# A four-layer graph network on one core: a loop of three turns is written out

**Profile.** The page is one execution under the profiler, slowest core; times in us unless marked ns, Lnnn a source line. Parts: engine busy times, 40 slices in busy tenths (PEclk is TensorE's granted clock), DMA queues, the critical chain, the costliest instruction groups (busy, mean ns, idle before and its releaser), DMA issues.

```text
span 1199.7 us, 26460 instructions
## 1 busy us (share of the span) xinstructions
PE 1061.5 (88%) x7936; PEld 997.0 (83%) x7936; DVE 1044.0 (87%) x4504; ACT 846.6 (71%) x2153; POOL 744.0 (62%) x976
## 2 busy tenths in 40 slices
PE   3468999999999999999999999999999999999863
PEld 2358988898998888988998888899888899988752
DVE  3978899999999989989998998999999999998641
ACT  3236777777787777777877877777777777777652
POOL 2345666666766666767666666667666667666542
PEclk9989999999999999999999999999999999999995
DMA  7000001000000000000000000000000000000000
GB/s 232 17 19 19 19 18 28 28 28 22 8 27 27 27 27 27 27 27 0 27 27 27 27 27 27 27 6 21 27 27 27 27 28 19 18 11 10 10 10 18
DMA packets 40384, 32.09 MB, mean 27 GB/s; under 512 B 2528, under 2 KB 40032, under 8 KB 40160
## 3 DMA queue, kind: packets, MB, share of 16 engines
q1 hardware_dynamic: 39712, 30.55, 8.4%
q10 hardware_dynamic: 576, 0.52, 0.2%
HBM read 22.68 MB, written 8.39 MB: 26 GB/s over the span
## 4 chain that ended last, share of the span: by engine, by line
DVE 43%; PE 32%; issue 10%; POOL 7%; ACT 6%; DMA 1%; DVEq 0%; POOLq 0%; SPq 0%; ACTq 0%
PE bank_c L617 12%; PE bank_d L617 7%; DVE x L1182 5%; PE bank_a L617 5%; DVE p L1280 4%; DVE norm_stats L1168 4%; PE bank_b L617 3%; DVE z L1121 3%; POOL norm_rstd L434 3%; DVE att_neg_max L1143 3%; DVE att_neg L1137 2%; DVE bias L1273 2%; DVE att_p L1156 2%; DVE h_s L1298 2%; DVE conv_l L1229 2%
## 5 line engine op out<-in xcount | busy, mean ns | idle before, releaser
L494 POOL TENSOR_TENSOR h_l<-h_s,h_h 128x512 fp32r<-128x512 f32 x128 | 162.9, 1285 | 87.8 <-ACT h_h L980 87.8
L617 PE MATMUL bank_c<-p_t,proj 128*128 128x128 f32 x1024 | 142.2, 282 | 9.0 <-DVE h_s L1298 7.6
L617 PEld LDWEIGHTS bank_c<-p_t,proj 128*128 128x128 f32 x1024 | 123.7, 191 | 22.4 <-DVE h_s L1298 20.5
L955 ACT COPY proj<-bank_c 128x344 f32<-128x344 f32 x192 | 85.0, 443 | 78.6 <-PE bank_c L617 75.9
L434 POOL TENSOR_TENSOR norm_rstd<-norm_var_eps,half_c 128x2 f32<-128x2 f32 x160 | 121.8, 761 | 10.3
L488 POOL TENSOR_TENSOR p<-p,rsum 128x512 f32<-128x512 f32 x64 | 66.6, 1041 | 93.3 <-DVE rsum L1286 93.3
L1168 DVE BATCH_NORM_STATS2 norm_stats<-norm_y 128x6 f32<-128x256 f32 x320 | 119.7, 415 | 2.5
L1280 DVE SCALAR_TENSOR_TENSOR p<-e 128x128 f32<-128x128 f32 x256 | 92.4, 413 | 20.5 <-ACT e L962 20.5
L1182 DVE TENSOR_SCALAR x<-norm_y,norm_moments,norm_rstd 128x256 f32<-128x256 f32 x192 | 100.1, 561 | 11.3 <-POOL norm_rstd L434 11.3
L617 PE MATMUL bank_c<-wh_h,xt_l 128*128 128x344 f32 x384 | 100.9, 344 | 7.2 <-ACT proj L955 4.2
L961 ACT ACTIVATE e<-z,bias 128x128 f32<-128x128 f32 x256 | 100.6, 393 | 3.8 <-DVE bias L1273 1.7
(11 more groups left out here) (171 smaller groups left out, 3615.7 us busy)
## 6 DMA issues: line engine op xcount, KB each, us to landing
xt_s<-x_t_in_dram SPq DMA_DIRECT2D x64, 128.0 KB, 2.2
x<-x_in_dram SPq DMA_DIRECT2D x32, 256.0 KB, 3.1
out_dram<-result SPq DMA_DIRECT2D x32, 256.0 KB, 3.1
proj<-ah_in_dram SPq DMA_DIRECT2D x1, 1024.0 KB, 9.6
e<-wh_in_dram SPq DMA_DIRECT2D x4, 256.0 KB, 7.4
h_s<-wo_in_dram SPq DMA_DIRECT2D x1, 1024.0 KB, 8.0
p<-w_t_in_dram SPq DMA_DIRECT2D x1, 512.0 KB, 10.4
p_t<-ff_in_dram SPq DMA_DIRECT2D x2, 256.0 KB, 5.5
```

The costliest lines, as they stand in the source:

```text
L494: pool.tensor_tensor(h_l[:, h, :, :, :], h_s[:, h, :, :, :], h_h[:, h, :, :, :].bitcast(F32), ALU.subtract).then_inc(h_lo, 1)
L617: last = nc.tensor.matmul(dst, left, right, start=(k == 0), stop=(k == len(pairs) - 1 and not open_end))
L955: nc.scalar.copy(proj3[:, b, third * FILL:(third + 1) * FILL], bank_c1[:, 0:FILL]).then_inc(head_proj_kept, 1)
```

**Starting point.**

| | before |
|---|---|
| median of three runs | 1203.33 us |
| span of the profiled execution | 1199.7 us |
| TensorE busy | 1061.5 us, 88% |
| VectorE busy | 1044.0 us, 87% |
| ScalarE busy | 846.6 us, 71% |
| GpSimd busy | 744.0 us, 62% |
| instructions counted | 26460 |
| chain that ended last | VectorE 43%, TensorE 32%, issue 10%, GpSimd 7%, ScalarE 6% |

**Computes.**

```python
x = _layernorm(x + _L0_gnn_ref(x, adj, W, a_src, a_dst))     # attention, slope 0.2
x = _layernorm(x + _L1_gnn_ref(x, adj, W, a))                # attention, out and h side by side
x = _layernorm(x + _L2_gnn_ref(x, adj, W, b))                # sum over the neighbours
x = _layernorm(x + _L3_gnn_ref(x, adj, W_heads, a_heads, W_out, a_out, w1, b1, w2, b2, gamma, beta))

def _gat_heads(x, adj, W, a):              # L3: 4 heads, elu, then 1 head, elu, then a feed-forward
    Wh = jnp.einsum('bnf,hfo->bhno', x, W)
    f1 = jnp.einsum('bhno,ho->bhn', Wh, a[:, :O])
    f2 = jnp.einsum('bhno,ho->bhn', Wh, a[:, O:])
    e = f1[:, :, :, None] + f2[:, :, None, :]
    e = jnp.where(e > 0, e, LEAKY_ALPHA * e)
    e = jnp.where(adj[None, None] > 0, e, NEG_INF)
    attn = jax.nn.softmax(e, axis=-1)
    return jnp.einsum('bhnm,bhmo->bhno', attn, Wh)
```

**Patch.** The loop goes: every engine's 39 turns are written out, so the turn's number is a constant everywhere, and so are the values awaited and the addresses. The conditions `has`, `last`, `again` and `third` are then decided while the program is built. The four `tick` operations are removed, and the waits ahead of them come to stand directly before the operations that follow. Nothing else is changed; the order of the steps in a turn stays.

```diff
 class Stage:
-    def __init__(self, n, looped):
+    def __init__(self, n):
         self.n = n
-        self.last = not looped and n == UNITS
+        self.last = n == UNITS
         self.before = n - 1
         self.two_before = n - 2
-        self.again = looped or n > 1
-        self.third = looped or n > 2
+        self.again = n > 1
+        self.third = n > 2
...
-def run_turns(eng, body):
-    for t in range(FIRST_LOOPED):
-        body(Turn(t))
-    with eng.Fori(FIRST_LOOPED, LAST_LOOPED + 2 - UNROLL, UNROLL) as t:
-        for k in range(UNROLL):
-            body(Turn(t + k, looped=True))
-    for t in range(LAST_LOOPED + 1, UNITS + LAST_LAG):
+def run_turns(body):
+    for t in range(UNITS + LAST_LAG):
         body(Turn(t))
...
                     pool.wait_ge(x3_biased, s.before)
-                pool.tensor_tensor(tick[:, :], zero_c[:, :], eps_c[:, :], ALU.add)
                 pool.tensor_tensor(x3_b[:, bass.ds(s.before % 2 * G, G), :], x3[:, :, :],
...
             def top(s, att):
                 dve.wait_ge(att.scored, s.n)
-                nc.vector.tensor_copy(att.tick[:, :], eps_c[:, 0:1])
...
             def moments(s, norm):
                 dve.wait_ge(norm.averaged, s.n * 2 - 1)
-                nc.vector.tensor_copy(norm.tick[:, :], eps_c[:, 0:1])
...
             def c_top(s, b):
                 dve.wait_ge(scored3, s.n * G - (G - 1 - b))
-                nc.vector.tensor_copy(tick3[:, :], eps_c[:, 0:1])
```

More of the change, by code:

```diff
@@ L80, with __init__ @@
 class Stage:
-    def __init__(self, n, looped):
+    def __init__(self, n):
         self.n = n
-        self.last = not looped and n == UNITS
+        self.last = n == UNITS
         self.before = n - 1
         self.two_before = n - 2
-        self.again = looped or n > 1
-        self.third = looped or n > 2
+        self.again = n > 1
+        self.third = n > 2
 class Turn:
-    def __init__(self, t, looped=False):
-        self.t, self.looped = t, looped
+    def __init__(self, t):
+        self.t = t
     def has(self, lag):
-        return self.looped or 0 <= self.t - lag < UNITS
+        return 0 <= self.t - lag < UNITS
     def at(self, lag, step, *which):
         if self.has(lag):
-            step(Stage(self.t + (1 - lag), self.looped), *which)
+            step(Stage(self.t + (1 - lag)), *which)
 LAST_LAG = 7
-UNROLL = 3
-FIRST_LOOPED = LAST_LAG + 2
-LAST_LOOPED = FIRST_LOOPED + (UNITS - 1 - FIRST_LOOPED) // UNROLL * UNROLL - 1
-def run_turns(eng, body):
-    for t in range(FIRST_LOOPED):
-        body(Turn(t))
-    with eng.Fori(FIRST_LOOPED, LAST_LOOPED + 2 - UNROLL, UNROLL) as t:
-        for k in range(UNROLL):
-            body(Turn(t + k, looped=True))
-    for t in range(LAST_LOOPED + 1, UNITS + LAST_LAG):
+def run_turns(body):
+    for t in range(UNITS + LAST_LAG):
         body(Turn(t))
@@ L149, in build @@
         half_c = sb("half_c", [P, G])
-        tick = sb("tick", [P, G])
         fb2_bc = sb("fb2_bc", [P, D])
@@ L188, in __init__ @@
                 self.bias = sb(f"{name}_bias", [P, 2, G])
-                self.tick = sb(f"{name}_tick", [P, 1])
                 self.e1 = sb(f"{name}_e1", [P, G, P])
@@ L262, in build @@
         bias3 = sb("bias3", [P, G, 2, H])
-        tick3 = sb("tick3", [P, 1])
         z3 = sb("z3", [P, G, H, P])
@@ L414, in turn @@
                 u.at(7, store)
-            run_turns(sp, turn)
+            run_turns(turn)
             sp.wait_ge(stored, 16 * UNITS)
@@ L599, in _ @@
                                pattern=[[-1, P]], channel_multiplier=1).then_inc(made, 1)
-            run_turns(pool, turn)
+            run_turns(turn)
         @block.tensor
@@ L873, in _ @@
             pe.wait_ge(made, 5)
-            run_turns(pe, turn)
+            run_turns(turn)
         @block.scalar
@@ L1112, in _ @@
             act.dma_start(b2_bc, over_rows(b2)).then_inc(b2_in, 16)
-            run_turns(act, turn)
+            run_turns(turn)
         @block.vector
@@ L1475, in _ @@
             dve.wait_ge(adj_made, 4)
-            run_turns(dve, turn)
+            run_turns(turn)
 def kernel(x, adj, L0_gnn_W, L0_gnn_a_src, L0_gnn_a_dst, L1_gnn_W, L1_gnn_a, L2_gnn_W, L2_gnn_b,
```

**Predicted.** Bound in steady turns by a ring of short hand-overs between VectorE and TensorE, both busy over nine tenths of the time. 1203.3 - 7.0 (loop's edge) - 9 (VectorE's copies) = 1187 us, 8 times in 10 between 1177 and 1198.

**Outcome.** Change in run time: +0.3%.

| | before | after |
|---|---|---|
| median of 20 runs each | 1203.34 us | 1206.6 us |
| ratio | | 1.003, 95% interval 1.0022 to 1.0039 |
| span of the profiled execution | 1199.7 us | 1207.8 us |
| VectorE busy | 1044.0 us, x4504 | 1033.1 us, x4184 |
| GpSimd busy | 744.0 us, x976 | 739.4 us, x944 |

The account below looks back on a forecast made before the run.

Parts of the forecast that it names:

- the loop's edge: At the six jumps back, VectorE's first operation of a turn idles 7.0 us in all; written out, these go.
- VectorE's copies: VectorE's 320 small copies, ten per unit, hold up successors by some 60 ns each; about half of 19 us goes, 9 us.
- the register waits: Register waits against constant waits: looped and written-out turns share the 33.73 us period, so this brings nothing by itself.
- GpSimd's 32 copies lie in its idle time: GpSimd's 32 small operations were taken to lie in its idle time; no gain was counted for removing them.
- the 0.86 us of issue time at GpSimd: In the chain at GpSimd, 0.86 us of issue time was read as the loop's jump showing there too.
- Code fetch, my way to the other side: 21 more turns fetched as new code, VectorE or TensorE running dry: 1 us lost each, 1208 us; slower overall given 0.05.
- The argument that I set against it: Written-out turns ahead of the loop and behind it show no such loss in their middle.

**Why the prediction was wrong.**

I forecast 1187 us from 1203.3 us: 7 us from the loop's edge, 9 us from VectorE's copies, nothing from GpSimd's additions, since they lay in its idle time, nothing from the register waits. Measured were 1206.6 us, a ratio of 1.003 (1.0022 to 1.0039).

- **The main cause: GpSimd's small addition was no idle work, it held back the sum behind it.** The step that failed is "GpSimd's 32 copies lie in its idle time", which priced them at nothing. The timeline of the kernel before shows no idle time around the addition: it starts as a product of 128x512 ends (939.72 + 1.27 against 940.95), and the sum follows it. It delayed that sum by 0.15 us, just enough for a 0.16 us operation of VectorE, the maximum of layer 3's last attention, to start 0.04 to 0.06 us ahead of it. Without the addition the sum starts 0.10 us ahead of the maximum, the maximum takes 1.21 us, and ScalarE gets the biases made from it about a microsecond later. With that addition alone put back into the changed kernel, a turn took 33.57 us in place of 34.20 and the kernel 1190.83 us (ratio 0.9903), against 1206.6 us (1.003) without it: 1.27%, 15.3 us. Put behind the sum it brought nothing (1208.57 us, ratio 1.0046).
- **Why the start order has such a price.** VectorE's maximum reads two operands from SBUF while GpSimd's sum reads SBUF too. With the maximum and the biases changed to read one of their operands from PSUM, GpSimd unchanged, the maximum took 0.17 us inside GpSimd's sum, a turn 32.53 us and the kernel 1159.52 us. By the Trainium skill, "SBUF — State Buffer", section "Who interferes with whom", whichever of two such instructions starts first blocks the other for its whole length; the trace agrees, with 1.21 us blocked against 0.16 us free; that VectorE's operation blocks the sum in its turn is not seen, as the sum took 1.29 us in either order.
- **The loop's edge: right.** I took 7.0 us for the six jumps back. The written-out turns with all small operations put back took 1195.26 us, ratio 0.9938 (0.9921 to 0.9954), that is 7.5 us less. The rows that I quoted beside it say a little less than 7.0 us: three turns with a jump took 102.23 us against 101.19, which is 6.2 us in six. One reading was wrong: the 0.86 us of issue time at GpSimd, which I took for the jump, is its wait for VectorE's averages; GpSimd stands idle about 0.9 us at that place in turns without a jump as well. The sum did not rest on it. The jump shows at VectorE: 7.0 us in six idle times ahead of its turn's first operation.
- **VectorE's copies: right in sign, too large in size.** I took 9 us, half of 320 times 60 ns. The ratio fell from 0.9938 to 0.9903 when they were taken out with GpSimd's addition in place, 4.2 us, and from 1.0099 to 1.003 without it, 8.3 us. In the traces a turn became 0.14 us shorter with the addition in place (33.71 to 33.57) and 0.15 us without it (34.35 to 34.20), some 4 us over 26 turns either way, of the 0.6 us a turn that ten copies of 60 ns make. Where the rest went was not traced.
- **Code fetch, my way to the other side: not it.** I had said that fetching new code might cost 1 us in each of 21 turns and give 1208 us. The written-out kernel with all small operations had turns of 33.71 us, no longer than the 33.73 us between the jumps of the loop. That 1208 lies near the measured 1206.6 us is chance: the way was another. The argument that I set against it leaned on turns behind the loop too, while the last row quoted for it (932.57 us) lies ahead of VectorE's first turn behind the loop; in the trace these turns did take 33.70 to 33.74 us (VectorE's negation at 940.83, 974.53, 1008.27 and 1042.00 us).
- **The account by ratios:** loop -0.62%, then copies -0.35%, then GpSimd's addition +1.27%, together +0.30%. The split depends on the order: with the copies still in place the addition is worth 1.61% (0.9938 to 1.0099), and the copies then 0.69%. The length of a turn is steadier: 0.63 and 0.64 us for the addition, 0.14 and 0.15 us for the copies.
- **What the trace before could have told.** VectorE's `att_neg_max` had a mean of 433 ns between 300 and 900 us, while its fastest took 160 ns, and nothing in the waits named a reason. That row mixes three attentions: the maximum of layer 3's last one took 1.21 us only in the six turns behind a jump, and another attention's took 0.61 us in 29 turns, before the change and after it. So the row told that VectorE is held up without a wait in this kernel; that the maximum in question escaped this by 0.05 us is seen only with both engines' timelines side by side.

**What to carry to other kernels.**

An operation whose result nobody needs may still set the start of the one behind it; before it is removed, look at what the other of VectorE and GpSimd starts within a tenth of a microsecond of that point. When the same small VectorE operation takes 0.16 us in one place and 1.2 us in another, lay GpSimd's timeline beside it: here this stall stood in the duration, not in the waits. Tuning the order of starts brought 1.27% here. Keeping one operand of the maximum and of the biases in PSUM, so that the order does not matter to them, brought 3.9% (1.003 to 0.964; that kernel's biases have other values), far more than the loop and all the copies.

**What the runs showed of the hardware.**

- A VectorE operation of 128x2 elements with two SBUF operands, started 0.09 to 0.11 us behind a GpSimd sum of 128x512, took 1.21 or 1.22 us; started 0.04 to 0.06 us ahead of it, 0.16 us; with one operand in PSUM, started 0.09 us behind it, 0.17 us.
- The decision hangs on 0.15 us of GpSimd's time, and 0.63 us of each turn follow from it (33.57 to 34.20): the effect was about four times as long as its cause.
- VectorE's negation, also with two SBUF operands, ended 0.01 to 0.03 us behind the end of GpSimd's product in the steady turns of both kernels. The start of the maximum behind it was thereby tied to GpSimd, and putting VectorE's copies back did not change the order (0.10 us behind, as without them).
- A jump back in the loop held VectorE for 1.17 us (7.0 us in six), with three turns of work between jumps; three turns with a jump took 1.04 us longer than three without.
